# A token list from one-hot products, and gathers in place of scatters, in a mixture-of-experts block

**Profiler page.** One profiled execution on the slowest core, in us unless ns is written; L12 is line 12 of the kernel. 1 busy time (PEld: TensorE's weight loads), 2 busy tenths in 40 slices (PEclk: granted clock), 3 DMA queues, 4 the chain that ended last, 5 costly groups with the idle time before them and its releaser, 6 DMA issues. The chain is left out here.

```text
span 870.9 us, 16838 instructions
## 1 busy us (share of the span) xinstructions
PE 770.4 (88%) x6084; PEld 650.0 (75%) x6084; DVE 569.2 (65%) x1307; ACT 472.8 (54%) x775; POOL 382.8 (44%) x346
## 2 busy tenths in 40 slices
PE   2779999999999988769999999973999999999993
PEld 2656777777777655558888889963989989989993
DVE  4666887888888787656867643332657757657662
ACT  4237777777777656535444334422655555655551
POOL 6543323343323233043444367771245545546545
PEclk9769999999999999979999999995999999999997
DMA  6998988899978711059310024224361553542211
GB/s 156 140 116 118 122 125 107 119 120 120 120 114 138 94 16 50 1 150 270 80 36 13 25 72 130 77 83 145 73 144 33 140 135 50 133 113 68 72 23 21
DMA packets 84038, 84.11 MB, mean 97 GB/s; under 512 B 14893, under 2 KB 80966, under 8 KB 82816
## 3 DMA queue, kind: packets, MB, share of 16 engines
q1 hardware_dynamic: 69376, 73.28, 44.7%
q0 software_dynamic: 14592, 9.88, 6.5%
HBM read 32.70 MB, written 33.88 MB: 76 GB/s over the span
## 5 line engine op out<-in xcount | busy, mean ns | idle before, releaser
L724 DVE TENSOR_REDUCE row_max<-bankM 128x4 f32<-128x1024 f32 x128 | 156.9, 1225 | 61.0 <-PE bankM L869 58.3
L1648 POOL DMA_INDIRECT out_dram<-y_w,tok x80 | 129.6, 1620 | 143.7 <-DVE y_w L1759 118.0
L616 ACT ACTIVATE probs<-bankS 128x1024 f32<-128x1024 f32 x120 | 123.3, 1027 | 78.8 <-PE bankS L896 78.7
L1689 ACT ACTIVATE e_h_hi<-e_bank_h,fc_b 128x384 fp32r<-128x384 f32 (+1 forms) x96 | 59.3, 618 | 105.1 <-PE e_bank_h L1791 105.0
L1450 PE MATMUL acc<-sh_hi,h_parts 128*128 128x256 f32 x512 | 103.8, 285 | 2.0 <-DVE h_parts L1413 2.0
L1769 DVE TENSOR_TENSOR e_h_lo<-e_h_f,e_h_hi 128x384 fp32r<-128x384 f32 (+1 forms) x96 | 56.9, 599 | 68.6 <-ACT e_h_f L1692 68.6
L1230 ACT ACTIVATE h_parts<-bank_t,sh_b 128x512 fp32r<-128x512 f32 x64 | 44.1, 689 | 100.4 <-PE bank_t L1422 96.9
L1836 PE MATMUL e_acc<-fc_hi,e_h_hi 128*128 128x256 f32 x320 | 91.9, 287 | 0.7 <-DVE e_h_lo L1769 0.7
L1836 PE MATMUL e_acc<-fc_lo,e_h_hi 128*128 128x256 f32 x320 | 89.3, 279 | 0.0
L1836 PE MATMUL e_acc<-fc_hi,e_h_lo 128*128 128x256 f32 x320 | 89.3, 279 | 0.0
L1450 PEld LDWEIGHTS acc<-sh_hi,h_parts 128*128 128x128 f32 x512 | 84.1, 191 | 4.6 <-DVE h_parts L1413 2.4
(11 more groups left out here) (283 smaller groups left out, 1935.6 us busy)
## 6 DMA issues: line engine op xcount, KB each, us to landing
slots_dram<-scratch SPq DMA_DIRECT2D x1, 10400.0 KB, 41.8
k_st<-k_hi SPq DMA_DIRECT2D x64, 128.0 KB
q_st<-q_hi SPq DMA_DIRECT2D x64, 128.0 KB, 4.3
scratch<-in_fcT_dram SPq DMA_DIRECT2D x8, 1024.0 KB, 4.9
x_res<-in_x_dram SPq DMA_DIRECT2D x16, 256.0 KB, 7.3
ctx_raw<-in_ctxT_dram SPq DMA_DIRECT2D x16, 256.0 KB, 7.3
k_st<-k_lo SPq DMA_DIRECT2D x32, 128.0 KB
q_st<-q_lo SPq DMA_DIRECT2D x32, 128.0 KB, 5.6
```

Of the source, the lines that this page charges most:

```text
L616: act.activation(probs[:, at:at + 2], bankS[:, :, :, :], ACT.Exp, scale=float(DK) ** -0.5).then_inc(exp_done, 1)
L724: dve.tensor_reduce(row_max[:, :, :, pair].rearrange("r c p -> r p c"), bankM[:, :, :, :], AX_X, ALU.max).then_inc(m_free, 1)
L1648: pool.indirect_dma_start(out=dram["out"].rearrange("b s d -> (b s) d"), out_offset=bass.IndirectOffsetOnAxis(ap=tok[m % 3][:, j:j + 1], a ...
L1689: act.activation(h_hi[b][:, 0:cols], bank_h[j % 2][:, 0:cols], ACT.Gelu, bias=b1[m // CH][:, j:j + 1])
```

**Starting point.**

- time, median of 3 runs: 874.44 us (873.58 to 875.11)
- the profiled execution: 872.81 us, its span 870.9 us
- TensorE (PE) busy: 770.4 us, 88% of the span
- VectorE (DVE): 569.2 us, 65%
- ScalarE (ACT): 472.8 us, 54%
- GpSimd (POOL): 382.8 us, 44%
- moved by DMA: 84.11 MB

**Computes.**

```python
s = sigmoid(xf @ proj_w.T + proj_b) + expert_bias
probs = softmax(log(clip(s, 1e-12)))                 # 8 experts
topk_w, topk_idx = top_k(probs, 2)                   # weights normalised to sum 1
kept_w, kept_pair = top_k(wmat, 1280)                # each expert keeps its 1,280 heaviest pairs
xe = xf[kept_tok]
h = gelu(einsum('ecd,ehd->ech', xe, fc1_w) + fc1_b)  # 512 hidden
oe = einsum('ech,edh->ecd', h, fc2_w) + fc2_b
y = zeros.at[kept_tok].add(oe * kept_w)
sh = gelu(xf @ sh1_w.T + sh1_b) @ sh2_w.T + sh2_b    # shared layer, 1,024 hidden
out = x + sh + y
```

**Change tried.** The slots of the kept pairs are turned into a list of tokens, one number for each of 80 x 128 slots, with TensorE: for 64 columns of 128 pairs VectorE makes a one-hot row of the slot's low seven bits and one-hot rows of its high bits, scaled by the token's number within its tile and by its tile, and 64 products in bf16 add them up in one bank. The rows of all tokens are written to DRAM once by direct transfers, behind a row of zeros that empty slots point at, and the setting to zero of the slots falls away. GpSimd gathers tiles of 128 rows into a ring of 40 tiles in SBUF: 28 of them in the block of the shared layer, 12 at the start of the experts' block, and 40 between the adds. The experts' chunks read that ring, and the loads of chunks fall away. In the shared layer the routing's products stand at later half steps, ScalarE's part of it at later steps too, and GpSimd keeps the low parts up to step 60 in place of 36. The loop over the four pairs of experts is written out. The buffers of the attention are laid out in another order.

```diff
+TILES = E_N * CAP // P
+XE_TILES = 40
+XE_EXPERTS = 4
+CHUNKS = [(0, 4), (4, 3), (7, 3)]
...
+HALF_TURN = 33
+HALF_SEARCH = [35 + 3 * r for r in range(SEARCH_STEPS)]
+HALF_LIMIT = 80
+HALF_SUMS = (82, 86, 90)
+LIST_GROUP = 8
+LIST_GROUPS = 2 * NT // LIST_GROUP
+HALF_LIST = [100 + 5 * n // 2 for n in range(LIST_GROUPS)]
+SLOT_TURN = 60
...
+
+
+def gather_tile(pool, dram, common, xe, t):
+
+    e = t // (CAP // P)
+    pool.indirect_dma_start(out=xe[:, t % XE_TILES, :], out_offset=None, in_=dram["rows"], in_offset=bass.IndirectOffsetOnAxis(ap=common["tok_of"][:, t:t + 1], axis=0),
+                            bounds_check=N_TOK, oob_is_err=False).then_inc(common["xe_in"][e % XE_EXPERTS], 16)
 
...
+            sp.dma_start(iota_f, dram["iota"].partition_broadcast(P)).then_inc(small_in, 16)
 
             sp.wait_ge(const, 2)
-            sp.dma_start(dram["slots"].rearrange("(p n) r -> p n r", p=P), zero_row[:, None, :].to_broadcast([P, E_N * CAP // P, ROW])).then_inc(zeroed, 16)
+            sp.dma_start(dram["rows"][0:1], zero_row[0:1, :]).then_inc(rows_out, 16)
+            sp.wait_ge(rows_ready, 1)
+            for first_tile, end, part in turn["rows"]:
+                sp.dma_start(dram["rows"][1 + first_tile * P:1 + end * P].rearrange("(t p) r -> p t r", p=P), part).then_inc(rows_out, 16)
 
             ov = dram["out"].rearrange("b (c p) d -> p (b c) d", p=P)
 
...
+            with sp.Fori(5, NS) as s:
                 write_out(s)
-
-            sp.wait_ge(sent, 16 * 2 * NT)
-            sp.dma_start(common["xe0"], dram["slots"][0:4 * P].rearrange("(t p) r -> p t r", p=P)).then_inc(common["xe0_in"], 16)
-            write_out(NS - 1)
 
         @block.gpsimd
         def _(pool):
...
                     pool.tensor_tensor(h_parts[:, b, 1], h_f[:, b % 2], h_parts[:, b, 0].bitcast(F32), ALU.subtract).then_inc(h_ready, 1)
 
-            pool.wait_ge(rows_ready, 1)
-            pool.wait_ge(slots_ready, 2)
-            pool.wait_ge(zeroed, 16)
-            for t in range(NT):
-                for k in range(2):
-                    pool.indirect_dma_start(out=dram["slots"], out_offset=bass.IndirectOffsetOnAxis(ap=slot[:, k, t:t + 1], axis=0),
-                                            in_=row_of(turn, t), in_offset=None, bounds_check=E_N * CAP - 1, oob_is_err=False).then_inc(sent, 16)
-            pool.wait_ge(sent, 16 * 2 * NT)
+            pool.wait_ge(listed, 1)
+            pool.wait_ge(rows_out, 16 * (1 + len(turn["rows"])))
+            for t in range(ROWS_B):
+                gather_tile(pool, dram, common, turn["xe"], t)
 
         @block.scalar
         def _(act):
...
 
 
+            drain(0)
             search_steps(0, 3)
-            drain(0)
+            drain(1)
             search_steps(3, 8)
-            drain(1)
-            search_steps(8, 14)
             drain(2)
-            search_steps(14, SEARCH_STEPS)
+            search_steps(8, 13)
+            drain(3)
...
                 link(dve.tensor_tensor(g1[:, :, :], g0[:, :, :], pick[:, :, :], ALU.mult))
-                link(dve.tensor_reduce(slot_f[:, :], over_experts(g1), AX_X, ALU.add))
-                dve.tensor_copy(slot[:, k], slot_f[:, :]).then_inc(slots_ready, 1)
+                link(dve.tensor_reduce(slot_f[:, k], over_experts(g1), AX_X, ALU.add))
+            link(dve.tensor_copy(slot_u[:, :], slot_f.rearrange("p k t -> p (k t)")))
+            dve.tensor_scalar(low_u[:, :], slot_u[:, :], P - 1, None, ALU.bitwise_and)
+            link(dve.tensor_scalar(high_u[:, :], slot_u[:, :], 7, None, ALU.logical_shift_right))
+            dve.tensor_copy(low_f, low_u[:, :])
+            link(dve.tensor_copy(high_f, high_u[:, :]))
+
+            drain(4)
+            for n in range(LIST_GROUPS):
+                if n >= 2:
+                    dve.wait_ge(listed_part, n - 1)
+                if n == 4:
+                    drain(5)
+                for q in range(LIST_GROUP):
+                    at = n * LIST_GROUP + q
+                    t = at % NT
+                    dve.tensor_scalar(hot_low[:, n % 2, q], iota[:, :], low_f[:, at:at + 1], None, ALU.is_equal)
+                    dve.tensor_scalar(hot_high[:, n % 2, q, 0], iota[:, 0:TILES], high_f[:, at:at + 1], token[:, 0:1], ALU.is_equal, ALU.mult)
+                    ins = dve.tensor_scalar(hot_high[:, n % 2, q, 1], iota[:, 0:TILES], high_f[:, at:at + 1], tile_f[:, t:t + 1], ALU.is_equal, ALU.mult)
+                ins.then_inc(hot, 1)
+            dve.wait_ge(listed_part, LIST_GROUPS)
+            link(dve.tensor_copy(list_f[:, :], bank_z[:, 0:TILES]))
+            link(dve.scalar_tensor_tensor(out=list_f[:, :], in0=bank_z[:, TILES:2 * TILES], scalar=float(P), in1=list_f[:, :], op0=ALU.mult, op1=ALU.add))
+            dve.tensor_copy(tok_of[:, :], list_f[:, :]).then_inc(listed, 1)
...
             dve.wait_ge(h_ready, SLOT_TURN)
-            drain(3)
             for g in range(SLOT_TURN, NS * JC):
-                if g % JC == 3:
-                    drain(g // JC - 1)
+                if g == SLOT_TURN + 1:
+                    drain(NS - 2)
                 dve.wait_ge(h_act, g + 1)
...
+                if half in HALF_LIST:
+
+                    n = HALF_LIST.index(half)
+                    pe.wait_ge(hot, n + 1)
+                    for q in range(LIST_GROUP):
+                        ins = pe.matmul(bank_z[:, 0:2 * TILES], hot_low[:, n % 2, q], hot_high[:, n % 2, q].rearrange("p w k -> p (w k)"), start=(n == 0 and q == 0),
+                                        stop=(n == LIST_GROUPS - 1 and q == LIST_GROUP - 1), skip_group_check=True)
+                    ins.then_inc(listed_part, 1)
...
-            body(0)
-            with eng.Fori(1, BODIES - 1) as k:
+        def rows_of(k, m):
+
+            first, tiles = BATCHES[m % CH]
+            at = (2 * k + m // CH) * TILES_E + first
+            return xe[:, at % XE_TILES:at % XE_TILES + tiles]
+
+        def rows_in(k, m):
+
+            e = 2 * k + m // CH
+            return common["xe_in"][e % XE_EXPERTS], 16 * TILES_E * (e // XE_EXPERTS + 1)
+
+        def bodies(body):
+            for k in range(BODIES):
                 body(k)
-            body(BODIES - 1)
 
...
-                first, tiles = BATCHES[m % CH]
-                src = dram["slots"].rearrange("(e t p) r -> p (e t) r", e=E_N, p=P)[:, bass.ds(e * (CAP // P) + first, tiles)]
-                sp.dma_start(xe[m % 2][:, 0:tiles], src).then_inc(xe_in[m % 2], 16)
-
-
             load_weights(0, 0)
-            load_chunk(0, 1)
-
             def body(k):
                 for m in range(BODY):
                     n = BODY * k + m
...
         def _(pool):
+            done = [ROWS_B]
+
+            def gather_through(end):
+
+                while done[0] < min(end, TILES):
+                    gather_tile(pool, dram, common, xe, done[0])
+                    done[0] += 1
+
+            gather_through(XE_TILES)
             pool.wait_ge(common["x_out"], 16 * NS)
 
             def body(k):
                 for m in range(BODY):
                     n = BODY * k + m
                     pool.wait_ge(y_ready, n + 1)
-                    pool.sem_inc(pool_past, 1)
                     for j in range(BATCHES[m % CH][1]):
 
                         pool.indirect_dma_start(out=dram["out"].rearrange("b s d -> (b s) d"), out_offset=bass.IndirectOffsetOnAxis(ap=tok[m % 3][:, j:j + 1], axis=0),
                                                 in_=y_w[m % 2][:, j, :], in_offset=None, bounds_check=N_TOK - 1, oob_is_err=False,
                                                 compute_op=ALU.add).then_inc(added[m % 2], 16)
+                    gather_through(XE_TILES + 5 * (n + 1) // 2)
                     if m % CH == CH - 1:
 
                         pool.wait_ge(added[m % 2], 16 * tiles_through(k, m))
                         pool.wait_ge(added[1 - m % 2], 16 * tiles_through(k, m - 1))
 
```

More of the change, by code:

```diff
@@ L107, in turned_piece @@
         return on.enter_context(nc.sbuf_tensor(name, [P, 2, half], F32R))
+    with ExitStack() as over:
+        xe = over.enter_context(nc.sbuf_tensor("xe", [P, XE_TILES, ROW], F32))
+    sb("rows_a", [P, ROWS_A, ROW])
+    q_f, k_f = sb("q_f", [P, 2, S]), sb("k_f", [P, 2, S])
+    q_hi, q_lo, k_hi, k_lo = (sb(n, [P, 2, S], F32R) for n in ("q_hi", "q_lo", "k_hi", "k_lo"))
+    xn = sb("xn", [P, TOK_TILES, D])
+    xnT_hi, xnT_lo = (sb(n, [P, DCH, S], F32R) for n in ("xnT_hi", "xnT_lo"))
     q_st = {n: sb(f"q_st{n}", [P, PAIRS, S], F32R) for n in (1, 2)}
     k_st = {n: sb(f"k_st{n}", [P, PAIRS, S], F32R) for n in (0, 1, 2)}
-    rows_a = sb("rows_a", [P, ROWS_A, ROW])
     with ExitStack() as over:
@@ L129, in turned_rows @@
         w2_raw = over.enter_context(nc.sbuf_tensor("w2_raw", [P, SH], F32))
[L130 to L136, removed]
     ctx_raw = sb("ctx_raw", [P, 2, DCH, S])
@@ L146, in turned_rows @@
         "xn": xn, "xnT_hi": xnT_hi, "xnT_lo": xnT_lo, "ctx_raw": ctx_raw, "ctx_hi": ctx_hi, "ctx_lo": ctx_lo,
```

(85 more changed lines are left out.)

6 lines of the change are left out of this document (1 added, 5 removed).

**Outcome.** Slower: a run takes 2.6% more time than it did.

The changed kernel takes 898.47 us (896.99 to 900.13, 4 runs) against 874.78 us (873.58 to 878.02, 4 runs) of the kernel before beside it: ratio 1.0261, 95% interval 1.0237 to 1.0285, slower. Its profiled execution has a span of 895.2 us against 870.9, so 24.3 us are to be found.

What follows compares the result with a forecast made beforehand. It took GpSimd to bound the kernel where the shared layer ends and the experts start; 874.4 us, plus 13 for the experts' later start, minus 2 for unrolled loops, gave 885 us, range 874 to 893.

Steps and rivals of the forecast that it cites:

- The block's end waits until GpSimd has issued its gathers: End of the shared layer's block: with 28 gathers put into it, it cannot end before GpSimd has issued them.
- A gather costs what a scatter costs: Gathers in the shared layer's block: 1.28 us from one start to the next, as for a scatter; 28 take 36 us.
- The experts begin 4 us after the last gather: Start of the experts' block: 4 us after the gathers end at 608, so at 612, 13 us later than 598.8.
- The routing's products on TensorE, standing wider apart, give some 4 us of waits back: Shared layer: TensorE's waits of the routing shrink by some 4 us, against 5 us added by 64 list products.
- The list adds 5 us to TensorE, which ends at 583, and the gathers start at 572: Shared layer's end: 64 list products add 5 us; the first gather starts about 11 us before TensorE's end at 583.
- The written-out loops give back 2 us: Behind the experts' start: unrolled loops give back perhaps 2 us, taken off the sum.
- Gathers for later experts fit between the adds: Experts' block: later gathers fit between GpSimd's adds, so little changes behind the experts' start.

**Why the prediction was wrong.**

The main cause of the measured outcome: 28 gathers, which GpSimd issues one after another in 37 us, stand in the shared layer's block, whose end waits for them, and they start only at 582.8 us. They stand behind GpSimd's last low part (the low half of the shared layer's hidden values), which ends at 582.6; that hangs on a product that TensorE makes behind the last product of the token list, and TensorE came to that product late, having waited 14.5 us in all for the one-hot rows that VectorE makes for the list. (The list itself was ready at 578.8.) The 64 scatters that they replace took GpSimd longer (1.37 us each), but ran under the shared layer from 504.3 us on and ended at 591.7. The experts so begin 24.6 us later, and the kernel's profiled execution is 24.3 us longer. With nothing changed but a faster making of the one-hot rows, the first gather started 16.1 us earlier and the span was 15.9 us shorter; with that, earlier places for the routing's and the list's products, and fewer low parts on GpSimd, the first gather started at 556.5, the experts began where they began before the change, and the kernel took 872.3 us against 873.4 for the kernel before.

Point by point, the prediction was 885 us (874 to 893), slower, and 898.5 was measured:

- The block's end waits until GpSimd has issued its gathers: right. With ten of them in the block and the rest behind it, the experts began at 600.5 us in place of 623.4.
- A gather costs what a scatter costs, 1.28 us from start to start, 36 us for 28: right, 1.33 and 37.3 us.
- The experts begin 4 us after the last gather: right, 3.3 us.
- The routing's products on TensorE, standing wider apart, give some 4 us of waits back: right, a little more. The waits of the shared layer other than for the list fell from 9.5 to 2.6 us, those for operands of the routing's products, a part of them, from 5.9 to 1.0.
- The list adds 5 us to TensorE, which ends at 583, and the gathers start at 572: this is the step that failed. TensorE ended at 596.6 and the gathers started at 582.8; that they start some 11 us before TensorE's end was near, 13.8. The eight groups of products themselves take 6.4 us (0.73 to 1.07 each), but TensorE waited 14.5 us more for their operands. The prediction priced the products and took the 192 VectorE instructions that feed them as free. They take 51 us (11 us of it lost to low parts on GpSimd, as told at the end), and the places of the products leave them about 30 (17 half steps of 1.41 us and the 6.4 us of the products). TensorE works in program order, so each late group holds the shared layer, and with it ScalarE and GpSimd's last low part, which stands ahead of the first gather. With the rows of eight columns made by four wide instructions in place of 24 narrow ones, they took about 36 us, the wait fell to 3.2 us and the gathers started at 566.7. How much comes of fewer low parts on GpSimd alone was not tried; in the changed kernel the list was ready 4.0 us before the first gather, in that with the wide rows 3.5.
- The written-out loops give back 2 us: not in the time. From the start of the experts to the end of the span it is 271.8 us, and was 272.1. Inside it TensorE's waits for chunks loaded from DRAM, 7.8 us, went with the loads, 3.7 us of waits for the low parts of VectorE came, and TensorE was busy for 2.0 us more (249.0 in place of 247.0). So TensorE's last product and the last add came 2.1 us earlier after the experts' start. But from the end of the last add to the end of the span it is 7.6 us in place of 5.8. No run was made with the loops alone, so neither difference can be put down to them, and what makes the end longer stays open.
- Gathers for later experts fit between the adds: right for the 52 that the change leaves there, with which the experts' block is no longer than before. It is not so for more: with 70 there GpSimd was full (49.0 us busy of each 60, and 0.30 in front of each of 37 instructions), and the block took 10.3 us longer.

The sum of the prediction with its failed step mended: gathers from 582.8 in place of 572, and 623 in place of 612 for the experts, gives 885 + 11, and the 2 us of the loops make 898.

**What to carry to other kernels.**

When work moves from one engine to products on TensorE, price the making of the operands on the engine that makes them and set it against the time between the places where TensorE will ask for them; in program order, a late operand holds everything behind it. When transfers that only one engine can issue are halved in number, ask first when the earliest can start: 64 that start at 504 us are done before 28 that start at 583. A wait at a block's end can be moved behind it only if the issuing engine has room there, which its busy time plus its gap in front of each instruction tells.

**What the runs showed of the hardware.**

VectorE's narrow bf16 instructions were held up whenever GpSimd made a low part. In VectorE's timeline of the changed kernel most one-hots take 0.24 or 0.29 us, but 11 take 1.3 to 1.4 us. GpSimd made 11 low parts in that time, and each of the long instructions lies on one of them. Two of the 11 pairs, from the timelines of both:

```profile
558.96 1.27 DVE L1439 TENSOR_SCALAR scratch<-iota,res_stats 128x128 bf16<-128x128 bf16 x1
...
574.76 1.30 DVE L1441 TENSOR_SCALAR scratch<-iota,res_stats,tile_f 128x80 bf16<-128x80 bf16 x1
...
558.87 1.30 POOL L1225 TENSOR_TENSOR h_parts<-w_raw,h_parts 128x512 fp32r<-128x512 f32 x1 [1.62 <-ACT w_raw L1250]
...
574.76 1.26 POOL L1225 TENSOR_TENSOR h_parts<-w_raw,h_parts 128x512 fp32r<-128x512 f32 x1 [2.09 <-ACT w_raw L1250]
```

Both of a pair end within 0.1 us of one another (560.23 and 560.17; 576.06 and 576.02), so VectorE loses about 1 us to each, 11 us of its 51. The Trainium skill, page "SBUF — State Buffer", section "Who interferes with whom", says that VectorE in a 2-port mode, which `tensor_scalar` can enter, and GpSimd take a shared pair of ports as an exclusive lock for a whole instruction, and the other is blocked. The trace agrees, at 1 us a time, and always at VectorE's cost: GpSimd's 11 took 1.26 to 1.39 us. Which of the two began first it does not settle, as the starts lie within 0.14 us of one another and in 4 of the 11 pairs VectorE's comes first. What was not tried is the list without low parts on GpSimd beside it.

The wide form, which makes the rows of eight columns in four instructions, is held up too: its 128x1024 comparison takes 1.21 us alone and 2.3 us in the three that began in the middle of a low part. There GpSimd's instruction is also longer, 1.7 to 2.0 us in place of 1.28. In that form 1,024 elements cost VectorE what eight narrow instructions do (0.16 us each from start to start, 1.3 us), but 640 cost 0.81 us as a comparison and 0.39 as a scaling, against 1.7 us for eight narrow ones of 80 elements: narrow instructions of 80 elements with two operations cost more (0.21 us) than those of 128 elements with one (0.16 us).
